# A graph layer and a masked attention layer: two blocks made one

### What is the reference?

```python
# adj: 512x512, about 3% non-zero; 8 heads of 64
# layer 0
h = adj @ x                                   # per batch
x = layernorm(x + h @ weight + bias)
# layer 1
q, k, v = x @ w_qkv                           # split by heads
a = softmax(where(adj == 0, -inf, q @ k.T * 64 ** -0.5))
o = (a @ v) @ w_proj + b_proj
x = layernorm(x + o + layernorm(o) * gamma + beta)
```

### Which lines change?

The second block is dissolved: the first layer's block is opened for the whole program, and the second layer's streams are appended to it. Semaphores of the first layer live to the end. The two transposes that ended the first layer's stream on TensorE are now among the first query and key matmuls of the second, and score steps 0 and 1 stand after three of the eight groups, step 2 after five. Where the barrier kept buffers apart, each engine now waits for the semaphore that says the old buffer is free. SyncE and GpSimd keep their orders. The diff, without the lines that only change their indent:

```diff
             def sem(name):
-                return first.enter_context(nc.semaphore(name))
+                return whole.enter_context(nc.semaphore(name))
...
-            with nc.Block() as block:
+            block = whole.enter_context(nc.Block())
...
             # tensor, layer 0
                     with pe.Fori(1, B, 1) as b:
                         batch(b)
-                    turn(B - 1, 2)
-                    turn(B - 1, 3)
+            def last_turn(pe, j):
+                pe.wait_ge(u_made, (B - 1) * 4 + (j + 1))
+                pe.wait_ge(utlo_made, (B - 1) * 4 + (j - 1))
+                for d in range(T):
+                    last = pe.transpose(turn_bank[j % 2][:, d * P:(d + 1) * P], u[:, j, d * P:(d + 1) * P],
+                                        ident[:])
+                last.then_inc(u_turned, 1)
...
+            l0_res_made, l0_utlo_made, l0_ub_made = res_made, utlo_made, ub_made
+            l0_ub_stored, l0_ut_stored = ub_stored, ut_stored
...
-            with nc.Block() as block:
...
             # tensor, layer 1
-                    qk_matmuls(0, 0, 96, begin=True)
-                    for k in range(3):
-                        scores(0, k)
+                qk_matmuls(0, 0, 12, begin=True)
+                last_turn(pe, 2)
+                qk_matmuls(0, 12, 12, begin=True)
+                last_turn(pe, 3)
+                qk_matmuls(0, 24, 12, begin=True)
+                pe.wait_ge(l0_res_made, 4 * B)
+                scores(0, 0)
+                scores(0, 1)
+                qk_matmuls(0, 36, 24, begin=True)
+                scores(0, 2)
+                qk_matmuls(0, 60, 36, begin=True)
+                pe.wait_ge(l0_utlo_made, 4 * B)
                     batch(0, last_part=False)
...
             # scalar, layer 1
-                    for i in range(2 * PAIRS):
+                for i in range(3):
                         qk_hi_part(0, i)
+                act.wait_ge(l0_ub_made, 4 * B)
                     exponent(0, 0)
+                qk_hi_part(0, 3)
                     exponent(0, 1)
+                for i in range(4, 2 * PAIRS):
+                    qk_hi_part(0, i)
+                for j in range(T):
+                    act.wait_ge(l0_ut_stored[j], 32 * B)
                     batch(0, last_part=False)
...
             # vector, layer 1
-                    for i in range(2 * PAIRS):
+                for i in range(3):
                         qk_lo_part(0, i)
                     masked_max(0, 0)
+                qk_lo_part(0, 3)
                     masked_max(0, 1)
                     inverse(0, 0)
+                for i in range(4, 2 * PAIRS):
+                    qk_lo_part(0, i)
+                dve.wait_ge(l0_ub_stored, 16 * B)
                     batch(0, last_part=False)
```

More of the change, by code:

```diff
@@ new lines, in graph_layers, with _, store_ut, store_ub @@
+            block = whole.enter_context(nc.Block())
+            @block.sync
+            def _(sp):
+                def store_ut(b, j):
+                    cols = slice(j * P, (j + 1) * P)
+                    sp.wait_ge(utlo_made, b * 4 + (j + 1))
+                    sp.dma_start(uth_dram[b, j], f32(ut_hi[:, :, cols])).then_inc(ut_stored[j], 16)
+                    sp.dma_start(utl_dram[b, j], f32(ut_lo[:, :, cols])).then_inc(ut_stored[j], 16)
+                def store_ub(b):
+                    sp.wait_ge(ub_made, b * 4 + 4)
+                    sp.dma_start(rows(ub_dram[b]), ub[:]).then_inc(ub_stored, 16)
+                def load_x(b):
+                    sp.wait_ge(xb_made, b * 4)
+                    sp.dma_start(x_in[:], rows(x[b])).then_inc(x_loaded, 16)
+                def more_w(first):
+                    for g in range(first, first + T):
+                        sp.wait_ge(wlo_made, g - 3)
+                        load_w(sp, g)
+                def batch(b, first=False, last=False):
+                    if not last:
+                        load_x(b + 1)
+                    if not first:
+                        store_ub(b - 1)
+                        store_ut(b - 1, 2)
+                        store_ut(b - 1, 3)
+                    if isinstance(b, int) and b < 2:
+                        more_w(4 + 8 * b)
+                    if last:
+                        sp.wait_ge(yz_done, b * 8 + 4)
+                        for j in range(T):
+                            sp.wait_ge(ut_stored[j], 32)
+                        load_u_turned(sp, 0)
+                    store_ut(b, 0)
+                    store_ut(b, 1)
+                    if isinstance(b, int) and b == 0:
+                        more_w(8)
+                batch(0, first=True)
+                batch(1)
+                with sp.Fori(2, B - 1, 1) as b:
+                    batch(b)
+                batch(B - 1, last=True)
+                store_ub(B - 1)
+                store_ut(B - 1, 2)
+                store_ut(B - 1, 3)
+                sp.wait_ge(ub_stored, 16 * B)
+                for j in range(T):
+                    sp.wait_ge(ut_stored[j], 32 * B)
@@ new lines, in _, with add_beta, add_b0, batch @@
+            @block.gpsimd
+            def _(pool):
+                def add_beta(b, j, first):
+                    pool.wait_ge(u_made, b * 4 + (j + 1))
+                    if j == 0 and not first:
+                        pool.wait_ge(ub_stored, b * 16)
+                    pool.tensor_tensor(ub[:, j, :], u[:, j, :], beta_row[:], ALU.add).then_inc(ub_made, 1)
+                def add_b0(b, j):
+                    pool.wait_ge(xlo_made, b * 4 + (j + 1))
+                    if not (isinstance(b, int) and b == 0):
+                        pool.wait_ge(res_made, b * 4 + (j - 3))
+                    pool.tensor_tensor(xb[:, j, :], x_in[:, j, :], b0_row[:], ALU.add).then_inc(xb_made, 1)
+                def batch(b, first=False, last=False):
+                    for j in range(T):
+                        pool.wait_ge(eps_added, b * 4 + (j + 1))
+                        pool.tensor_tensor(rstd[:, j:j + 1], var_eps[:, j:j + 1], half_neg[:], ALU.pow)\
+                            .then_inc(rstd_made, 1)
+                        if not last:
+                            add_b0(b + 1, j)
+                    for j in range(T):
+                        add_beta(b, j, first)
+                pool.wait_ge(b0_loaded, 16)
+                for j in range(T):
+                    add_b0(0, j)
+                pool.wait_ge(rows_loaded, 48)
+                batch(0, first=True)
+                with pool.Fori(1, B - 1, 1) as b:
+                    batch(b)
+                batch(B - 1, last=True)
@@ new lines, in _, with y, z, turn @@
+            @block.tensor
+            def _(pe):
+                def y(b, j, first=False):
+                    bank = yz_bank[j]
+                    if not first:
+                        pe.wait_ge(res_made, b * 4 + (j - 3))
+                    n = 0
+                    for a, c in ((x_hi, adjt_hi), (x_hi, adjt_lo), (x_lo, adjt_hi)):
+                        if j == 0 and c is adjt_hi:
+                            pe.wait_ge(xhi_made if a is x_hi else xlo_made, b * 4 + 4)
+                        for m in range(T):
+                            last = pe.matmul(bank[:], a[:, m, j * P:(j + 1) * P], c[:, m, :],
+                                             start=n == 0, stop=n == 11)
+                            n += 1
+                    last.then_inc(yz_done, 1)
+                def z(b, j):
+                    bank = yz_bank[j]
+                    if isinstance(b, int) and b == 0 and j == 0:
+                        pe.wait_ge(w0lo_made, T)
+                    for m in range(T):
+                        if j == 0:
+                            pe.wait_ge(ylo_made, b * 4 + (m + 1))
+                        for i, (a, c) in enumerate(((yt_hi, w0_hi), (yt_hi, w0_lo), (yt_lo, w0_hi))):
+                            last = pe.matmul(bank[:], a[:, m, j * P:(j + 1) * P], c[:, m, :],
+                                             start=m == 0 and i == 0, stop=m == 3 and i == 2)
+                    last.then_inc(yz_done, 1)
+                def turn(b, j, free=True):
+                    pe.wait_ge(u_made, b * 4 + (j + 1))
+                    if free:
+                        pe.wait_ge(utlo_made, b * 4 + (j - 1))
+                    for d in range(T):
+                        last = pe.transpose(turn_bank[j % 2][:, d * P:(d + 1) * P], u[:, j, d * P:(d + 1) * P],
+                                            ident[:])
+                    last.then_inc(u_turned, 1)
+                def batch(b, first=False):
+                    y(b, 0, first)
+                    if not first:
+                        turn(b - 1, 2)
+                    y(b, 1, first)
+                    if not first:
+                        turn(b - 1, 3)
+                    y(b, 2, first)
+                    y(b, 3, first)
+                    z(b, 0)
+                    z(b, 1)
+                    z(b, 2)
+                    turn(b, 0, free=not first)
```

(223 more changed lines are left out.)

954 lines of the change are left out of this document (311 added, 643 removed).

### What does the profiler show before the change?

The page is one execution under the profiler, slowest core; times in us unless marked ns, Lnnn a source line. Parts: engine busy times, 40 slices in busy tenths (PEclk is TensorE's granted clock), DMA queues, the critical chain, the costliest instruction groups (busy, mean ns, idle before and its releaser), DMA issues.

```text
span 3676.2 us, 64437 instructions
## 1 busy us (share of the span) xinstructions
PE 3585.8 (98%) x18960; PEld 2877.8 (78%) x18960; DVE 2878.6 (78%) x6681; ACT 2137.9 (58%) x4505; POOL 1533.4 (42%) x2311
## 2 busy tenths in 40 slices
PE   8999999989999999999999999999999999999996
PEld 6888888867777777777777777777777777777775
DVE  7666666646888888888888888888888888888887
ACT  4444444436666666666666666666666666666664
POOL 4555555523333333433344343333334333333334
PEclk9999999999999999999999999999999999999998
DMA  6555555540111111111111111111111111111120
GB/s 195 183 183 181 174 171 171 178 133 24 47 53 55 52 46 46 46 46 46 46 46 46 49 48 46 46 51 46 46 51 46 46 49 48 46 46 46 46 57 32
DMA packets 344957, 276.18 MB, mean 75 GB/s; under 512 B 13664, under 2 KB 275808, under 8 KB 344928
## 3 DMA queue, kind: packets, MB, share of 16 engines
q1 hardware_dynamic: 344928, 275.83, 24.8%
HBM read 141.56 MB, written 134.22 MB: 75 GB/s over the span
## 4 chain that ended last, share of the span: by engine, by line
PE 30%; issue 22%; POOL 17%; DVE 7%; ACT 2%; POOLq 0%; DVEq 0%; ACTq 0%
PE bank L795 10%; POOL probs L672 9%; PE bank L813 6%; PE bank L739 4%; PE bank L728 4%; POOL t L688 4%; PE bank L762 4%; POOL o_rstd L678 2%; DVE o_stats L975 1%; PE bank L779 1%; DVE probs L935 1%; POOL probs L669 1%; DVE o L992 1%; DVE pt_lo L949 1%; ACT probs L849 1%
## 5 line engine op out<-in xcount | busy, mean ns | idle before, releaser
L849 ACT ACTIVATE probs<-probs,bias_row 128x512 f32<-128x512 f32 x1024 | 730.5, 715 | 657.1 <-DVE bias_row L935 657.1
L949 DVE TENSOR_TENSOR pt_lo<-bank,pt_hi 128x512 fp32r<-128x512 f32 x1024 | 667.8, 684 | 102.9 <-ACT pt_hi L857 92.8
L672 POOL TENSOR_SCALAR probs<-probs,inv_sums 128x480 f32<-128x480 f32 (+1 forms) x1024 | 684.9, 682 | 0.0
L935 DVE CUSTOM_DVE_ANT_0 probs<-bank,mask_bias 128x512 f32<-128x512 f32 x1024 | 661.4, 684 | 0.0
L857 ACT ACTIVATE pt_hi<-bank 128x512 fp32r<-128x512 f32 x1024 | 555.6, 595 | 154.2 <-PE bank L739 151.0
L669 POOL TENSOR_TENSOR probs<-probs,inv_sums 128x32 f32<-128x32 f32 x512 | 122.6, 239 | 1242.8 <-DVE inv_sums L941 1238.9
L739 PE MATMUL bank<-ident,probs 128*128 128x128 f32 x4096 | 535.0, 274 | 17.3 <-POOL probs L672 14.9
L739 PEld LDWEIGHTS bank<-ident,probs 128*128 128x128 f32 x4096 | 478.4, 140 | 88.2 <-POOL probs L672 22.5
L779 PE MATMUL bank<-x_hi,w_hi 128*128 128x512 f32 x1024 | 408.2, 399 | 35.4 <-DVE ot L967 22.3
L779 PE MATMUL bank<-x_hi,w_lo 128*128 128x512 f32 x1024 | 412.9, 403 | 0.0
L779 PE MATMUL bank<-x_lo,w_hi 128*128 128x512 f32 x1024 | 401.8, 392 | 0.0
(11 more groups left out here) (90 smaller groups left out, 7644.3 us busy)
## 6 DMA issues: line engine op xcount, KB each, us to landing
x_in<-in_x_dram SPq DMA_DIRECT2D x32, 1024.0 KB, 5.8
ut_hi<-ut_hi_sb SPq DMA_DIRECT2D x128, 256.0 KB, 3.6
ut_lo<-ut_lo_sb SPq DMA_DIRECT2D x128, 256.0 KB, 3.7
u_beta_rows<-ub SPq DMA_DIRECT2D x32, 1024.0 KB, 4.4
x_hi<-ut_hi SPq DMA_DIRECT2D x128, 256.0 KB, 4.2
x_lo<-ut_lo SPq DMA_DIRECT2D x128, 256.0 KB, 4.6
out_dram<-o SPq DMA_DIRECT2D x128, 256.0 KB, 3.1
ub_row<-u_beta_rows SPq DMA_DIRECT2D x124, 256.0 KB, 2.9
```

Of the source, the lines that this page charges most:

```text
L672: pool.tensor_scalar(probs[:, k % 2, a, cols], probs[:, k % 2, a, cols], inv_sums[:, k % 4, a:a + 1], 0.0, ALU.mult, ALU.add)\
L849: act.activation(probs[:, k % 2, a, :], probs[:, k % 2, a, :], ACT.Exp, bias=bias_row[:, k % 4, a:a + 1], scale=-1.0, accum_out=sums[:, k ...
L935: dve.tensor_tensor_reduce(probs[:, k % 2, a, :], s_bank[k % 2][a][:], mask_bias[:, k % T, :], -SCALE, 3.0e38, ALU.add, ALU.min, bias_row[ ...
L949: dve.tensor_tensor(pt_lo[:, a, :, cols], t_bank[a][:].rearrange("p (m n) -> p m n", m=T), f32(pt_hi[:, a, :, cols]), ALU.subtract).then_i ...
```

### How long did it take before?

| | before |
|---|---|
| device time, median of 3 runs | 3679.9 us (3678.37 to 3680.13) |
| the profiled execution: time, span | 3677.95 us, 3676.2 us |
| TensorE busy | 3585.8 us (98%) |
| VectorE busy | 2878.6 us (78%) |
| ScalarE busy | 2137.9 us (58%) |
| GpSimd busy | 1533.4 us (42%) |
| mean granted TensorE clock | 0.992 |

### What was expected?

TensorE's order of work and the handover between the blocks were taken to bind, not engine throughput. The stretch's terms sum to 28.7 us against 44.50, so 15.8 us go: 3664 us, 8 times in 10 within 3659 to 3669.

### Did it help?

| | before | after |
|---|---|---|
| device time, median of 6 runs each | 3678.34 us (3676.91 to 3680.13) | 3663.82 us (3660.82 to 3666.65) |
| the profiled execution: time, span | 3677.95, 3676.2 us | 3666.65, 3664.8 us |
| TensorE busy | 3585.8 us | 3585.7 us |
| mean granted TensorE clock, profiled execution | 0.992 | 0.993 |

The account below looks back on a forecast made before the run.

Parts of the forecast that it names:

- What bounds the seam: Where the change acts: TensorE's order of work and the handover between the blocks bind, not any engine's throughput.
- The sum: Second transpose group of the last batch to first turned probabilities: 28.7 us against 44.50, so 15.8 us go.
- the load of the first queries' input: Last load before the first queries: issued at 773.65, landing 4.6 us later at 778.3; may cost 0.3 us.
- the three transpose groups: TensorE's transposes in the stretch: 0.66 us each, 2.0 us together.
- the 96 matmuls: Query and key matmuls on TensorE in the stretch: 0.229 us each, 22.0 us together.
- the scores: Three score steps on TensorE in the stretch: 0.80 us each, 2.4 us together.
- The new wait ahead of the third group of matmuls: ScalarE and VectorE take up the first query only after the last transpose, behind 24 matmuls: about 2.0 us.
- the named way to a slow end: Granted clock halves in the new wait, staying low over 96 matmuls: 22 us more, 3686 us; slower had chance 0.02.
- the waits of the first score steps: Masked maxima, exponents and normalisation of the first step: 3.5 us of waiting before, now run under the key matmuls.
- The 3.5 us: Waiting in the kernel before for the first score step's masked maxima, exponents and normalisation, put at 3.5 us.
- Nothing later changes: After the stretch, no time changes, since batch 0 begins in the same order.

### Why the prediction came out, and which of its terms were off

The main cause of the 14.5 us is the handover between the two blocks. Before, TensorE stood for 11.52 us at the seam, where the two layers meet, and it did not stand for its data. With the blocks joined and TensorE's old order kept, the kernel took 3664.13 us against 3678.99, the whole gain of the change (3663.82 against 3678.34), and its first query matmul began 12.0 us earlier.

- What bounds the seam: the prediction said the handover and TensorE's order, not an engine's throughput. Right: TensorE's busy time is unchanged (3585.8 and 3585.7 us). The handover was dear by what SyncE still had to do: with the barrier kept and only the last stores (`u + beta` and the last four halves) put behind it, TensorE began 0.36 us after GpSimd's last add, 8.0 us earlier than before, and the kernel took 3672.09 us. The last 3.0 us of waiting were for GpSimd's adds, which the second layer's first matmuls don't need. The Trainium skill's page "DMA: Bandwidth & Descriptors", section "Rules for kernel authors", advises to issue a transfer early, compute, and wait for its semaphore late. The trace agrees: the stores land as late as before (the next load, which waits for them, is issued at 793.94 us, 793.43 before), and nobody on the critical path waits for them.
- The sum: from the second transpose group of the first layer's last batch to the first turned probabilities of the second layer ("the stretch") 28.7 us were forecast, against 44.50 before. One trace of the changed kernel has 33.72, a second 29.94. The forecast of 15.8 us of gain compares with 10.8 and 14.6 in the two traces and with 14.5 us in the times.
- The mis-sized term is the load of the first queries' input. It was given 0.3 us of waiting, from 4.6 us between issue and landing. TensorE waited 1.85 and 1.27 us for it in the two traces. In the first the last load was also issued 2.0 us later than before (775.65 instead of 773.65) and took 4.84 us, in the second it took 5.30. The 4.6 us are a median over 128 loads. The trace of the kernel before has the very load, the last of eight in a row, issued at 773.65, and it took 5.5 us there:

```profile
x_lo<-ut_lo SPq DMA_DIRECT2D x1, 256.0 KB, 5.5
```

- In the second trace the other terms came out thus: the three transpose groups 1.49 us (2.0 forecast), the 96 matmuls 22.88 (22.0; a group of 12 behind a wait takes 3.02 us, one that follows others 2.78), the scores 2.48 (2.4).
- The new wait ahead of the third group of matmuls, forecast at 2.0 us and put down to the last transpose behind 24 matmuls, was 2.01 us, released by VectorE's low part of the first query. With one transpose moved ahead of the first group and one behind it, it vanished and the kernel took 3661.28 us, against 3664.40 for the changed kernel beside it. So this place of the transposes costs time against a better one. Against the old place it gains next to nothing: with both transposes ahead of the matmuls the stretch was 29.07 us against 29.94, and the times don't tell the two apart (3665.45 and 3664.40 us in two jobs).
- The clock: the sum had none, and the named way to a slow end had 1.2 GHz over all 96 matmuls, 22 us. The truth lies between. In one execution of the changed kernel the groups behind the waits of 1.85 and 2.01 us took 4.60 and 4.61 us, in another, behind waits of 1.27 and 2.01 us, 3.02 each: 3.2 us in one and nothing in the other. The most in any trace here was twelve of the 96 matmuls at 1.2 GHz in a row, with the barrier kept and the stores behind it. The Trainium skill's page "TensorE: Matmul & The Clock Gate", section "What's actually happening", names these two clocks and says that the number of slow matmuls at a kernel's start differs from run to run of one kernel. The two traces show the same at a place in the middle of one.
- Scores among the matmuls: the forecast took the waits of the first score steps as covered. With the scores put back behind all matmuls TensorE waited 1.14 and 1.28 us for them, and the stretch was 31.97 us, 2.0 more than in the second trace of the changed kernel; both ran at full clock. That term is right in the trace. In the times it is not clear of the noise (3666.81 and 3664.40 us in two jobs). The 3.5 us that the prediction gives these waits in the kernel before are read too high: TensorE stood for 1.14 and 1.20 us there. The sum doesn't use them.
- "Nothing later changes": span less stretch is 3631.7 us before and 3631.1 after. Right.

That the predicted 3664 us met 3663.82 is partly luck. The gain was forecast 1.3 us too high, and the 3679.9 us from which it was taken, a median of three runs, was 1.6 us above the median of six, 3678.34. In the stretch itself the misses don't cancel: it was 1.2 us longer than forecast in one trace and 5.0 in the other, by the load and by the clock.

The times of the variants don't follow their stretches: with both transposes ahead the stretch was 29.07 us, the median time 3665.45. Two things of the record stand behind this. The traced execution of that kernel was the fastest of its five, 3660.70 us. And executions of one kernel differ by the granted clock: of 16 of the kernel before, the nine with a mean clock of 0.991 took 3678.82 to 3680.33 us, the seven with 0.992 or 0.993 took 3674.02 to 3678.75. What stays open is why the clock differs from one execution to the next, and why the long middle of the second layer, at a granted clock of 1.00 throughout, still took 2674.5 to 2676.6 us in the eight traces.

### What carries over to other kernels?

Ask of every barrier which engine comes to it last and with what: here it was the queue of stores, done 8 us behind the last addition, while the barrier itself cost under 0.4 us. Joining two stages, or just moving the last stores past the barrier and waiting by name where a buffer is written again, gives most of that time back before any reordering (11.6 and 7.1 us of the stretch here). When work is then put among the matmuls, look at what the other engines must do with it first: a transpose that stands two groups late holds up the engines that must empty the bank of the first group, and cost TensorE 2.01 us here.

### What did the runs show of the hardware?

- A wait of 2.01 us on TensorE was followed by a group of 12 matmuls in 4.61 us in one execution and in 3.02 us in another of the same kernel. A wait of 2.56 us was followed by eight matmuls at 1.2 GHz in one kernel and by none in another, where the same work stood ahead of it. A single trace doesn't price such a wait.
- In the kernel before, the last 256 KB store ahead of the barrier was issued at 788.96 us and landed 4.0 us later, where the median of its kind is 3.7. It and the two transfers ahead of it held the queue for 1.16, 1.37 and 1.42 us in issuing, where the same stores earlier in that batch took 0.53 to 0.64.
- A load of 256 KB whose median is 4.6 us from issue to landing took 4.8 to 5.7 us in these traces at the end of a row of eight.
